# Normalisations and second moments moved in front of the copies of turned exponentials, in an attention and mixture-of-experts kernel

**Profile.** One profiled execution on the slowest core, in us unless ns is written; L12 is line 12 of the kernel. 1 busy time (PEld: TensorE's weight loads), 2 busy tenths in 40 slices (PEclk: granted clock), 3 DMA queues, 4 the chain that ended last, 5 costly groups with the idle time before them and its releaser, 6 DMA issues. The chain is left out here.

```text
span 1318.8 us, 31499 instructions
## 1 busy us (share of the span) xinstructions
PE 1197.9 (91%) x8222; PEld 843.9 (64%) x8223; DVE 1038.3 (79%) x2816; ACT 698.9 (53%) x1453; POOL 595.0 (45%) x774
## 2 busy tenths in 40 slices
PE   3689999999999999999999697999999999999995
PEld 2377777777777777777777564555545555555553
DVE  4578888888888888888888437998977777777774
ACT  1767767677676776767677444333223333333332
POOL 2255555555555554554555100677413444334433
PEclk9899999999999999999999798999999999999997
DMA  6578686776867768677686643444843333333332
GB/s 174 163 242 288 237 290 233 258 268 244 291 223 278 253 246 292 235 277 248 246 288 234 225 127 104 129 116 137 202 81 54 55 55 56 56 56 55 55 55 28
DMA packets 105188, 235.88 MB, mean 179 GB/s; under 512 B 24536, under 2 KB 65248, under 8 KB 96704
## 3 DMA queue, kind: packets, MB, share of 16 engines
q1 hardware_dynamic: 89984, 211.23, 48.4%
q0 software_dynamic: 15168, 24.23, 9.4%
HBM read 124.43 MB, written 110.99 MB: 179 GB/s over the span
## 5 line engine op out<-in xcount | busy, mean ns | idle before, releaser
L411 ACT ACTIVATE S<-S,low 128x128 f32<-128x128 f32 (+3 forms) x515 | 289.5, 563 | 188.3 <-DVE low L534 176.1
L541 DVE COPY PT<-pT 128x512 f32<-128x512 f32 (+1 forms) x352 | 224.3, 637 | 70.5 <-PE pT L712 66.6
L1500 PE MATMUL ph<-W,xT 128*128 x568 | 268.9, 596 | 0.0
L534 DVE CUSTOM_DVE_ANT_0 S<-pK,R 128x128 f32<-128x128 f32 (+3 forms) x516 | 241.9, 478 | 4.6 <-issue 2.7
L704 PE MATMUL pK<-kz,qz 128*128 128x128 f32 (+3 forms) x516 | 199.1, 391 | 23.7 <-DVE low L534 23.0
L712 PE MATMUL pT<-ident,S 128*128 128x128 f32 x1280 | 203.8, 279 | 8.7 <-ACT S L411 5.5
L1056 POOL DMA_INDIRECT out_dram<-y_both,add_idx x71 | 119.1, 1678 | 201.4 <-DMA out_dram<-y_both,add_idx 185.6
L405 ACT ACTIVATE E<-pE 128x512 f32<-128x512 f32 (+1 forms) x364 | 199.1, 548 | 5.2 <-PE pE L698 3.4
L1222 DVE TENSOR_TENSOR u<-ph,B 128x512 f32<-128x512 f32 x206 | 139.7, 687 | 58.7 <-PE ph L1500 49.4
L712 PEld LDWEIGHTS pT<-ident,S 128*128 128x128 f32 x1280 | 146.6, 141 | 37.5 <-issue 21.4
L357 POOL TENSOR_SCALAR_AFFINE_SELECT R<-R 128x512 f32<-128x512 f32 x130 | 82.4, 634 | 169.5 <-DMA R<-rel 155.4
(11 more groups left out here) (174 smaller groups left out, 1884.7 us busy)
## 6 DMA issues: line engine op xcount, KB each, us to landing
rel<-E SPq DMA_DIRECT2D x33, 1024.0 KB, 4.8
R<-rel SPq DMA_DIRECT2D x33, 1024.0 KB, 5.6
rel<-E SPq DMA_DIRECT2D x33, 768.0 KB, 4.0
R<-rel SPq DMA_DIRECT2D x33, 768.0 KB, 6.6
rel<-E SPq DMA_DIRECT2D x33, 512.0 KB, 2.9
R<-rel SPq DMA_DIRECT2D x33, 512.0 KB, 4.8
scratch<-in_L_ffn_w_dram SPq DMA_DIRECT2D x40, 256.0 KB, 2.9
xrow<-slot_rows SPq DMA_DIRECT2D x71, 128.0 KB, 2.0
```

The costliest lines, as they stand in the source:

```text
L411: nc.scalar.activation(s, s, ACT.Exp, bias=low[i][:, h:h + 1], scale=-1.0).then_inc(expd, 1)
L534: nc.vector.tensor_tensor_reduce(out=S[i][:, h, :], in0=pK[h % 2][:, 0:WIDTH[i]], in1=R[i][:, h, :], scale=-SCALE, scalar=-MASKED, op0=ALU ...
L541: nc.vector.tensor_copy(PT[n % 2][:, h:h + len(hs), 0:i + 1, :], place(n, h)[:, 0:len(hs) * (i + 1), :].rearrange("p (h j) q -> p h j q", ...
L1500: return nc.tensor.matmul(ph[k][:], rows, W13[:, e, c, at:at + F2], start=(c == 0), stop=(c == KD - 1))
```

**Starting point.**

| | us |
|---|---|
| time, median of 3 runs | 1324.28 (1323.54 to 1325.64) |
| the profiled execution's own time | 1320.53 |
| its span | 1318.8 |
| TensorE matmul busy | 1197.9 (91%) |
| VectorE busy | 1038.3 (79%) |
| ScalarE busy | 698.9 (53%) |
| GpSimd busy | 595.0 (45%) |

**Computes.**

```python
def attention(query, key, value, ...):            # B x 512 x 256, 16 heads of 16
    QEr = einsum('bhsd,ld->bhsl', q, Er)
    Srel = _skew(QEr)
    QK = einsum('bhsd,bhtd->bhst', q, k)
    attn = softmax(where(causal, (QK + Srel) / sqrt(16), -inf))
    return einsum('bhst,bhtd->bhsd', attn, v)

x = x + tanh(g_xattn[0]) * attention(_layernorm(x), ctx_1024, ctx_1024, ...)
x = x + tanh(g_ffn[0]) * ffn(_layernorm(x), ...)  # 8 experts, top 2, and a shared expert
```

**Modification.**

`normalize` of tile 0 stays at the end of the first unit of group 0. Tiles 1, 2 and 3 are normalised inside the second, third and fourth units, straight in front of a `copy_t` (at the third step of the second unit, at the second step of the other two). The four `moments_after` go from the unit ends of group 2 to the second steps of the third and fourth units of groups 1 and 2, again in front of a `copy_t`. The wait for the residual goes into `moments_after`.

```diff
+        NORMALIZED = {(1, 2): 1, (2, 1): 2, (3, 1): 3}
+        MEASURED = {(1, 2, 1): 0, (1, 3, 1): 1, (2, 2, 1): 2, (2, 3, 1): 3}
...
             def moments_after(b, i):
 
+                if i == 0:
+                    dve.wait_ge(x_done, finished(b, 0))
                 tile = (TB * b + TILES - TB + i) % TILES
...
                     for h in range(HS):
                         if h == 1 and i == 0:
                             copy_o(b, n - 1)
+                        if c == 0 and (i, h) in NORMALIZED:
+                            tile = NORMALIZED[i, h]
+                            normalize((TB * b + TB + tile) % TILES, tile)
+                        if (c, i, h) in MEASURED:
+                            moments_after(b, MEASURED[c, i, h])
                         if turn_heads(i, h):
                             copy_t(b, n, turn_heads(i, h))
...
                     dve.wait_ge(av, ended(b, n - 1))
-                    if c == 0:
-                        normalize((TB * b + TB + i) % TILES, i)
-                    if c == 2:
-                        if i == 0:
-                            dve.wait_ge(x_done, finished(b, 0))
-                        moments_after(b, i)
+                    if c == 0 and i == 0:
+                        normalize((TB * b + TB) % TILES, 0)
```

**Effect.** The edit saved 0.54% of the run time.

| | before | after |
|---|---|---|
| time, median of 5 runs | 1324.28 us (1323.47 to 1325.64) | 1317.18 us (1316.20 to 1319.05) |
| ratio, 95% interval | | 0.9946, 0.9932 to 0.9961 |
| the profiled execution's own time, its span | 1320.53, 1318.8 us | 1316.55, 1314.9 us |
| VectorE idle ahead of copies of turned exponentials (page, part 5) | 70.5 us | 57.1 us |
| TensorE idle ahead of products (page, part 5) | 23.7 us | 24.3 us |

The change saves 7.1 us, by the interval 5.2 to 9.0 us. The profiled execution of before was 3.8 us faster than the median of its runs, so the two spans differ by 3.9 us only.

What follows compares the result with a forecast made beforehand. The prediction took TensorE to bound the batch loop: 0.8 us won per batch less 0.2 us given back is 0.6 us, times 8 batches 4.8 us, or 1319.5 us, with a range of 1312.5 to 1325.5 us.

Steps and rivals of the forecast that it cites:

- TensorE bounds the loop: Batch loop: TensorE busy 18.03 of 19.76 us in the first head group, 18.51 of 20.33 us in the third.
- Only its idle time in the group can be won: First and third head groups: at most TensorE's idle 1.73 and 1.82 us per batch are there to be won.
- the 1.82 us, and the 0.86 us left of it: Third group: TensorE's idle time per batch, and what remains without the 0.96 us wait for a score.
- The new places are in waits for TensorE: Copies where VectorE waits 0.76 or 0.99 us for TensorE's transposes; a 0.4 us normalisation or a moments pair fits.
- the 0.2 us that were to be given back: Second group: loss of 0.2 us per batch allowed for the two moments that now stand there.
- The stretched normalisation loses its neighbour: First group: a normalisation usually about 0.4 us took 1.44 us beside a GpSimd subtraction; moved, it should lose that neighbour.
- I take half, 0.8 us per batch: First and third groups: half of the 0.77 and 0.86 us of TensorE idle time left is won.
- TensorE's 0.96 us wait for a score at the end of the fourth unit: First and third groups: 0.96 us each, ending behind copies and scores that are not moved, so not won.
- The way to the other side: Third unit's normalisation stretched to 1.44 us beside GpSimd, moments delaying copies: 0.5 us per batch, 1328.3 us; slower by over 0.2%: 0.11.

**Why the prediction was right, and which of its steps were not.**

**The main cause.** Each pass of the batch loop handles four groups of heads. Before the change, the moments of the fourth tile, with a copy of all four, stood on VectorE at the end of the third group, between the last two scores ahead of the copy that takes the group's sums out of PSUM. They held the next score back by 1.27 us at a place where that copy has 0.73 us of slack, and cost 0.54 us per pass; with the other three moments moved and this piece left, the third group took 20.29 us, with all four moved 19.75 us. The other three cost 0.19 us: with them in place, a residual add that a GpSimd copy had stretched made the group longer (20.30 us at an add of 0.48 us, 20.72 us at 0.93 us), and with them moved it didn't. Together that is 0.73 us per pass (20.48 to 19.75 us), 5.7 us in eight passes; the loop in the traces is 5.1 us shorter, and the measured 7.1 us has an interval of 5.2 to 9.0 us. The group lengths show the cause; the times of the variants are too coarse to split the 7.1 us by.

**TensorE bounds the loop: right. Only its idle time in the group can be won: not borne out.** The first group has 2.8 us of VectorE idle and 19.75 us of length after the change, the same length as before with 2.16 us idle. But in the third group, 0.58 us shorter in the pass shown, TensorE's idle time stayed as it was (1.82 and 1.81 us) and its busy time fell from 18.51 to 17.94 us. The copy of the sums had come so late that five more TensorE instructions ran ahead of it, and TensorE waited 0.29 us for it behind the border of the group. That wait went, and the fourth group's idle time, which the prediction had not looked at, fell from 1.46 to 1.12 us. Over a whole pass only 0.31 of the 0.85 us won stood as idle time. So the 1.82 us, and the 0.86 us left of it, are not where the win came from.

**The new places are in waits for TensorE, and the pieces nearly free there: right.** The waits of 0.99 and 0.76 us shrank to 0.33 and 0.43 us; the one in front of which the fourth tile's moments now stand was used up, without a delay for TensorE. The second group, which took in two of the moments, did not grow (21.49 to 21.38 us, and the 0.11 us are its residual adds, stretched less), so the 0.2 us that were to be given back weren't. Seven pieces changed place, not the eight that the prediction counts (the first tile's normalisation stays); its sum doesn't use the count.

**The stretched normalisation loses its neighbour: right, and worth nothing.** It fell from 1.44 to 0.41 us. But the step "I take half, 0.8 us per batch" took half of what was left in the first group and half of what was left in the third, and there it failed: the first group gained 0.00 us, the third 0.73. With the normalisations moved alone the kernel took 1323.88 us, a ratio of 1.0002 (0.9988 to 1.0016). VectorE was late by 1.36 us at the start of the third unit, ran on without a wait, and was level again at the second copy of the fourth unit. Late work in the middle of a group is caught up with; late work at its end isn't.

**TensorE's 0.96 us wait for a score at the end of the fourth unit is out of reach: right.** It is 0.96 us after the change as well. Of the 0.73 us won in the third group 0.54 us lies just behind it, at the copy of the sums; the prediction had taken 0.43 us for this group.

**The sum.** 4.8 us forecast, 5.7 us by the third group. The forecast 1319.5 us lies 2.3 us above the measured 1317.18. One group was put too high by 0.4 us, one too low by 0.3 us, and the 0.2 us of the second group wasn't paid; errors of both signs made the total come close, and that is luck.

**The way to the other side: it didn't come.** The normalisation in the third unit began late in the first of GpSimd's two subtractions and ahead of the second, and took 0.41 to 0.52 us in six of eight passes, 0.68 and 0.77 us in the others, not 1.44. A risk that the prediction didn't have was in the kernel before already, where the residual add of the second group took 0.60 to 0.87 us in seven of eight passes, and it showed most in a variant. With the fourth moments moved alone, the kernel took 1326.11 us beside 1323.19 us, a ratio of 1.0027 (1.0011 to 1.0043): the moved moments stood too close behind the third ones (0.35 us of TensorE's time), and in the fourth group the residual add began together with a GpSimd copy in each pass and took 0.87 or 0.91 us instead of 0.48, which made that group 0.38 us longer. With that GpSimd copy cut to 16 columns the add took 0.48 us in seven of eight passes, and the ratio was 0.9996.

**What stays open.** How much the normalisations add to the moments. All moments moved without them gave 0.9973 (0.9954 to 0.9993), the whole change 0.9946 (0.9932 to 0.9961), measured at another time; the intervals overlap, and the traces differ by collisions of the residual add that fall differently in each execution. The stretch behind the loop, the same instructions in every kernel, took between 581.3 and 585.8 us in the eight traces, which alone can hide or feign 2 us. Why the variant with the fourth moments moved alone was 2.9 us slower on the median, while its traced loop was only 0.5 us longer, isn't settled either; the traced execution was the fastest of its twelve, 2.8 us below their median.

**What to carry to other kernels.**

Ask of each piece of side work not only how long it is, but how much slack its own engine has between it and the next point where the engine that sets the pace waits for a result. A piece of 1.44 us in the middle of a stage cost nothing here, and a chain that held VectorE up for 1.27 us at the stage's end cost 0.54 us, its length less the 0.73 us of slack there. Moving a part of such a piece can be as good as moving all of it: its first 0.42 us, left at the end, didn't lengthen the group. And spread moved pieces: two of them a few instructions apart cost 0.35 us where either alone fitted. And read the pacing engine's idle time over a whole pass, not over one stage: in the third group 0.58 us were won while TensorE's idle time in it stayed at 1.8 us.

**What the runs showed of the hardware.**

An add with two operands in SBUF on VectorE and a copy from SBUF on GpSimd don't share time evenly: with the add 0.11 us ahead it kept its 0.48 us and GpSimd's copy was stretched from 0.61 to 0.84 us; with both starts within 0.02 us of each other the copy kept 0.61 us and the add was stretched to 0.86 or 0.91 us. The change-over lies close: over all the traces, an add that began 0.04 us ahead of the copy still took 0.93 us, and one that began 0.05 us ahead kept its 0.48 us while the copy took 0.91 us. A start moved by a tenth of a microsecond, in an engine that is busy for less than half of the span, so decides on 0.39 us of the loop's length. The Trainium skill, SBUF — State Buffer, section "Who interferes with whom", says that a VectorE instruction with two SBUF inputs contends with a GpSimd instruction that reads SBUF, and its section "SBUF: two separate sides" that whichever starts first keeps the shared ports for its whole instruction while the other fully blocks. The traces agree that one of the two loses, but not that it is always the one recorded as the later (the adds 0.02 to 0.04 us ahead lost), and they measure by how much: the add that began with the 0.61 us copy ended 0.27 us behind it, at 424.43 against 424.16 us, less than its own 0.48 us.
